# Attention and mixture of experts in one kernel: when blocks are prepared, when a chunk's rows and weights are requested, and which banks the last tiles use

### Which function is being tuned?

```python
def _attn(q_in, k_in, v_in, wq, bq, wk, bk, wv, bv, wo, bo, causal):
    Q = (q_in @ wq + bq).reshape(Bq, Sq, H, HD)          # K and V alike
    scores = jnp.einsum('bqhd,bkhd->bhqk', Q, Kp) / jnp.sqrt(jnp.float32(HD))
    if causal:
        scores = jnp.where(mask, scores, -jnp.inf)
    a = jax.nn.softmax(scores, axis=-1)
    return jnp.einsum('bhqk,bkhd->bqhd', a, V).reshape(Bq, Sq, Dm) @ wo + bo

def _moe(x, rw, rb, w1, b1, w2, b2):
    router_weights = jax.nn.softmax(xf @ rw + rb, axis=-1)
    topw, topi = jax.lax.top_k(router_weights, K)        # K = 2 of E = 8
    topw = jax.nn.softmax(topw, axis=-1)
    h = jax.nn.gelu(jnp.einsum('td,edf->etf', xf, w1) + b1[:, None, :], approximate=False)
    eo = jnp.einsum('etf,efd->etd', h, w2) + b2[:, None, :]
    return jnp.einsum('etd,te->td', eo, combine)         # combine: topw at topi

x = _layernorm(x + _attn(x, x, x, ..., True), ln1_g, ln1_b)
x = _layernorm(x + _attn(x, encoder_output, encoder_output, ..., False), ln2_g, ln2_b)
x = _layernorm(x + _moe(x, ...), ln3_g, ln3_b)
```

### What does the change do?

Four things change. Self attention's block 0 is prepared in slots -5 to -3 (before: -4 to -2), block 1 in -2 to 0 (before: 0 to 2), block 2 in 1 to 3 (before: 4 to 6), and the late weights and the expert weights are requested at the ends of slots 1 and 3 (before: both at the start of slot 0). TensorE's first work waits for the first loads, no longer for the cast of the constants. A chunk opens in the same slot, but its first tile runs one slot later, and its weights and rows are requested at the opening or, where a buffer is in use by tiles of that slot or later, at the tile that stands three tiles (weights) or two pairs (rows) ahead, across chunks. Tiles in slots after the end of attention use two banks in turn for `up`, for the copied result and for the turned rows.

```diff
+def prepared_from(b):
+    return (-5, -2, 1)[b] if b < 3 else 4 * (b - 1)
+
+def prepared(slot, d):
+    return next((Block(b) for b in range(NBLK) if prepared_from(b) + d == slot), None)
...
-MOE0 = [SCATTER[c] + -(-2 * NT[c] // scatters_in(SCATTER[c])) + 1 for c in range(CHUNKS)]
+OPEN = [SCATTER[c] + -(-2 * NT[c] // scatters_in(SCATTER[c])) for c in range(CHUNKS)]
+MOE0 = [o + 2 for o in OPEN]
...
+        self.tail = TILE_SLOT[m] > ATTENTION_END
+        self.settled = m >= 2 and TILE_SLOT[m - 2] > ATTENTION_END
...
+FIRST_OF = {Tile(m).pair: m for m in reversed(range(NMOE))}
+
+def weights_after(m):
+    n = m + WB - 1
+    return Tile(n) if n < NMOE and OPEN[Tile(n).c] <= TILE_SLOT[m] else None
+
+def rows_after(m):
+    n = FIRST_OF.get(Tile(m).pair + XB - 1) if m == FIRST_OF[Tile(m).pair] else None
+    return Tile(n) if n is not None and OPEN[Tile(n).c] <= TILE_SLOT[m] else None
+
+def asked_at_open(slot):
+    for c in range(CHUNKS):
+        if OPEN[c] == slot:
+            own = range(FIRST_TILE[c], FIRST_TILE[c] + TILES_OF[c])
+            w = [Tile(m) for m in own if m < WB - 1 or TILE_SLOT[m - WB + 1] < slot]
+            r = [Tile(m) for m in own if m == FIRST_OF[Tile(m).pair] and (
+                Tile(m).pair < XB - 1 or TILE_SLOT[FIRST_OF[Tile(m).pair - XB + 1]] < slot)]
+            return w, r
+    return [], []
...
+        def turned_x(x):
+            return bank[:, ROW if x.tail and x.par else TURN, 2 * P:3 * P].bitcast(f16)
+
+        def expert_h(x):
+            return bank[:, SC if x.tail and x.par else H_B, :]
+
+        def expert_y(x):
+            return bank[:, KEYS + x.par if x.tail else TURN, 3 * P:4 * P]
...
             def load_tile_weights(x):
+                sp.wait_ge(rows_ready, x.c + 1)
...
             def load_pair_rows(x):
+                sp.wait_ge(scattered[x.c], 16 * 2 * NT[x.c])
+                sp.wait_ge(cleared, 16 * CHUNKS)
...
             def slot(g):
-                if g == 0:
-                    load_late_weights()
-                    load_experts()
...
                 for x in tiles_in(g):
-                    if not x.half:
-                        if y := x.near(2 * XB - 2):
-                            load_pair_rows(y)
-                        if y := x.near(-2):
-                            store_pair(y)
-                    if y := x.near(WB - 1):
+                    if y := rows_after(x.m):
+                        load_pair_rows(y)
+                    if not x.half and (y := x.near(-2)):
+                        store_pair(y)
+                    if y := weights_after(x.m):
                         load_tile_weights(y)
...
-                if (c := chunk_opens(g)) is not None:
-                    x = Tile(FIRST_TILE[c])
-                    sp.wait_ge(rows_ready, c + 1)
-                    ...
-                    for d in range(WB - 1):
-                        load_tile_weights(x.near(d))
-                    sp.wait_ge(scattered[c], 16 * 2 * NT[c])
-                    sp.wait_ge(cleared, 16 * CHUNKS)
-                    for d in range(XB - 1):
-                        load_pair_rows(x.near(2 * d))
+                by_weights, by_rows = asked_at_open(g)
+                for x in by_weights:
+                    load_tile_weights(x)
+                for x in by_rows:
+                    load_pair_rows(x)
+                if g == 1:
+                    load_late_weights()
+                if g == 3:
+                    load_experts()
...
         def _(pe):
-            pe.wait_ge(cbf_ready, 2)
+            pe.wait_ge(first_in, 16 * FIRST_WEIGHTS)
...
             def turn_tile(x):
-                turn_free()
+                if x.tail and x.par:
+                    pe.wait_ge(*((tx_done, x.m - 1) if x.settled else (v_done[CROSS], NBLK)))
+                else:
+                    turn_free()
...
             def up(x):
-                    pe.wait_ge(h_done, x.m)
-                v = bank[:, H_B, :]
+                    pe.wait_ge(h_done, x.m - 1 if x.settled else x.m)
+                v = expert_h(x)
...
             def down(x):
-                turn_free()
+                if x.tail:
+                    pe.wait_ge(*((y_done, x.m - 1) if x.settled else (exp_done[CROSS], TILES)))
+                else:
+                    turn_free()
```

More of the change, by code:

```diff
@@ L212, in group_in @@
     return next((f for f in range(NBLK) if GROUP_SLOT[f] == slot), None)
-FIRST, END = -4, GROUP_SLOT[-1] + 6
+FIRST, END = -5, GROUP_SLOT[-1] + 6
 def routed_at(slot, d):
@@ L355, in build @@
         SC, KEYS, O_B, TURN, ROW, H_B = 0, 2, 4, 5, 6, 7
-        turned_o, turned_y, expert_y = [bank[:, TURN, P * k:P * k + P] for k in (0, 1, 3)]
-        turned_x = bank[:, TURN, 2 * P:3 * P].bitcast(f16)
+        turned_o, turned_y = [bank[:, TURN, P * k:P * k + P] for k in (0, 1)]
+        def turned_x(x):
[4 more added lines that the diff above has]
+            return bank[:, KEYS + x.par if x.tail else TURN, 3 * P:4 * P]
         q_scr = [[dram(f"q_scr{a}{p}", [P, 4, BT], f16) for p in range(2)] for a in range(2)]
@@ L501, in load_tile_weights @@
             def load_tile_weights(x):
+                sp.wait_ge(rows_ready, x.c + 1)
+                if x.m == 0:
+                    sp.wait_ge(zeroed, ZEROED)
+                    sp.wait_ge(moe_kept, 16 * KEPT)
                 row = sp.value_load(tile_row[x.c][0:1, x.k:x.k + 1], min_val=0, max_val=(E - 1) * P)
@@ L535, in slot @@
                     clear_rows(c)
+                self_b = prepared(g - 1, 1)
                 before_t, before_s = divmod(g - 1, 4)
-                self_b, cross_b = Block(before_t + 1), Block(before_t - 1)
-                if before_s == 1 and self_b.exists():
+                cross_b = Block(before_t - 1)
+                if self_b:
                     send_q(SELF, self_b)
@@ L563, in slot @@
                     fetch_k(CROSS, cross_b)
-                if (c := chunk_opens(g)) is not None:
-                    x = Tile(FIRST_TILE[c])
-                    sp.wait_ge(rows_ready, c + 1)
-                    if c == 0:
-                        sp.wait_ge(zeroed, ZEROED)
-                        sp.wait_ge(moe_kept, 16 * KEPT)
-                    for d in range(WB - 1):
-                        load_tile_weights(x.near(d))
-                    sp.wait_ge(scattered[c], 16 * 2 * NT[c])
-                    sp.wait_ge(cleared, 16 * CHUNKS)
-                    for d in range(XB - 1):
-                        load_pair_rows(x.near(2 * d))
+                by_weights, by_rows = asked_at_open(g)
[7 more added lines that the diff above has]
+                    load_experts()
             load_tokens(SELF, Block(0))
@@ L806, in copy_turned @@
                 act.wait_ge(tx_ready, x.m + 1)
-                act.activation(xT[x.par][:, :], turned_x, ACT.Copy).then_inc(tx_done, 1)
+                act.activation(xT[x.par][:, :], turned_x(x), ACT.Copy).then_inc(tx_done, 1)
             def gelu(x):
@@ L813, in gelu @@
                     act.wait_ge(y_ready, x.m - 1)
-                act.activation(hid[x.par][:, :, :].rearrange("p c t -> p (c t)"), bank[:, H_B, :], ACT.Gelu,
+                act.activation(hid[x.par][:, :, :].rearrange("p c t -> p (c t)"), expert_h(x), ACT.Gelu,
                                scale=1 / W1_SCALE).then_inc(h_done, 1)
@@ L821, in copy_y @@
                     act.wait_ge(y_out[x.yb], 16 * (x.pair // YB))
-                act.activation(y_t[x.yb][:, x.half, :], expert_y, ACT.Copy).then_inc(y_done, 1)
+                act.activation(y_t[x.yb][:, x.half, :], expert_y(x), ACT.Copy).then_inc(y_done, 1)
             def tile_step(x):
@@ L832, in slot @@
                 t, s = divmod(g, 4)
-                sa, ca = Block(t + 1), Block(t - 1)
+                ca = Block(t - 1)
                 tiles = tiles_in(g)
@@ L857, in slot @@
                     tile_step(x)
[L858 to L865, removed]
+                if s == 0 and ca.exists():
+                    act.wait_ge(inT_ready[CROSS], ca.times(1, 1))
+                if sa := prepared(g, 0):
+                    turned(SELF, sa)
+                if s == 0 and ca.exists():
+                    turned(CROSS, ca)
+                if sa := prepared(g, 1):
                     act.wait_ge(k_ready[SELF], sa.times(1, 1))
@@ L868, in slot @@
                     high(SELF, sa, k_ready, k_hi, k_hl, bk, k_out, 1)
[L869 to L875, removed]
+                sa = prepared(g, 2)
+                if sa:
+                    act.wait_ge(v_ready[SELF], sa.times(1, 1))
+                if s == 2 and ca.exists():
+                    high(CROSS, ca, q_ready, q_hi, q_hl, bq, q_out)
+                if sa:
+                    v_high(SELF, sa)
                 if s == 3 and ca.exists():
@@ L1120, in final_norm, with low_parts @@
                 last.then_inc(f_norm, 1)
-            def low_parts(s, sa, ca):
-                if s == 1 and sa.exists():
+            def low_parts(g):
+                t, s = divmod(g, 4)
```

(68 more changed lines are left out.)

### What did one profiled run look like?

How to read it: one execution, slowest core, us unless ns; L and a number is a source line. 1 busy time by engine, 2 the same in 40 slices (tenths; PEclk the granted TensorE clock), 3 DMA queues, 4 the chain that set the end, 5 groups by cost and what they waited for, 6 DMA issues and landing times. The chain is left out here.

```text
span 859.8 us, 21405 instructions
## 1 busy us (share of the span) xinstructions
PE 583.1 (68%) x7898; PEld 457.1 (53%) x7898; DVE 483.5 (56%) x1319; ACT 472.4 (55%) x857; POOL 402.2 (47%) x611
## 2 busy tenths in 40 slices
PE   2576767577378889498877976886785777488300
PEld 1343455344267667376665755765674667477200
DVE  4467696677657787278988773677631014124021
ACT  1235444333369989389987974876753355244100
POOL 7132233236414448147554861556582216474364
PEclk9987687776889999699999997999887899799755
DMA  4624456722526464356644633645553478578110
GB/s 101 177 81 140 133 160 199 237 76 75 145 94 190 144 179 146 116 156 184 177 125 148 200 108 127 189 126 171 155 181 105 145 229 255 182 254 265 60 37 24
DMA packets 144518, 128.91 MB, mean 150 GB/s; under 512 B 12608, under 2 KB 125904, under 8 KB 144416
## 3 DMA queue, kind: packets, MB, share of 16 engines
q1 hardware_dynamic: 139360, 116.80, 45.3%
q0 software_dynamic: 5056, 10.76, 4.3%
HBM read 89.37 MB, written 40.24 MB: 151 GB/s over the span
## 5 line engine op out<-in xcount | busy, mean ns | idle before, releaser
L945 DVE TENSOR_REDUCE row_max<-bank 128x16 bf16<-128x1024 f32 x64 | 78.3, 1224 | 115.8 <-PE bank L1292 115.2
L659 POOL TENSOR_TENSOR prob_lo<-probT,prob_hi 128x384 f16<-128x384 f32 x64 | 71.2, 1112 | 119.7 <-ACT prob_hi L773 119.2
L1410 PE MATMUL bank<-w_in,w_hl 128*128 128x128 f32 x792 | 116.8, 293 | 0.0
L1410 PEld LDWEIGHTS bank<-w_in,w_hl 128*128 128x128 f32 x792 | 102.6, 203 | 0.4
L1340 PE MATMUL bank<-consts,o_n 128*128 128x64 f32 x256 | 47.5, 315 | 69.1 <-DVE o_n L964 60.4
L682 POOL DMA_INDIRECT w_hl<-ys,pos x64 | 63.7, 995 | 55.0 <-DMA ys<-w_hl 31.8
L770 ACT ACTIVATE probT<-bank 128x1024 f32<-128x1024 f32 x64 | 65.6, 1024 | 37.4 <-PE bank L1316 36.9
L1399 PE MATMUL bank<-xT,w_in 128*128 128x128 f16 x1188 | 85.1, 223 | 0.0
L1340 PEld LDWEIGHTS bank<-consts,o_n 128*128 128x128 f32 x256 | 39.0, 219 | 83.1 <-issue 54.9
L668 POOL DMA_INDIRECT xs<-x_hl,pos x64 | 67.7, 1058 | 32.4 <-issue 18.0
L1380 PE MATMUL bank<-ident_f,xs_tile 128*128 128x128 f16 x198 | 28.5, 227 | 77.7 <-DMA xs_tile<-xs 51.8
(11 more groups left out here) (149 smaller groups left out, 1587.4 us busy)
## 6 DMA issues: line engine op xcount, KB each, us to landing
w_in<-w_scr SPq DMA_DIRECT2D x99, 512.0 KB, 3.9
q_scr<-q_hl SPq DMA_DIRECT2D x64, 128.0 KB
k_scr<-k_hl SPq DMA_DIRECT2D x64, 128.0 KB
q_st<-q_scr SPq DMA_DIRECT2D x32, 256.0 KB, 3.6
k_all<-k_scr SPq DMA_DIRECT2D x128, 64.0 KB, 2.5
xs_tile<-xs SPq DMA_DIRECT2D x47, 128.0 KB, 4.3
ys<-w_hl SPq DMA_DIRECT2D x47, 128.0 KB, 2.1
xs<-xs_tile SPq DMA_DIRECT2D x2, 1472.0 KB, 6.8
```

Of the source, the lines that this page charges most:

```text
L659: pool.tensor_tensor(p_lo[u.buf][:, h, :], probT[u.buf][:, h, :], p_hi[u.buf][:, h, :], ALU.subtract).then_inc(lo_second[u.kind], 1)
L945: dve.reduce_max(row_max[u.buf][:, :], bank[:, SC:SC + 2, :].rearrange("p a (h k) -> p (a h) k", k=S), AX.X).then_inc(max_done[a], 1)
L1410: last = pe.matmul(expert_y, hid[x.par][:, c, :], w2_t[x.wb][:, c, :], start=False, stop=c == FC - 1, skip_group_check=True)
```

### What were the times without the change?

| what | before |
|---|---|
| time, median of 3 runs | 862.97 us (854.73 to 866.02) |
| the profiled execution's own time | 861.59 us |
| its span in the profile | 859.8 us |
| TensorE matmuls busy | 583.1 us (68%) |
| VectorE, ScalarE, GpSimd busy | 483.5, 472.4, 402.2 us |
| granted TensorE clock, mean | 0.858 of full speed |
| moved by DMA | 128.91 MB |

### What was expected?

TensorE's in-order program was taken as the bound, stalled 51.8 us for chunks' first rows. Terms 16 + 21 + 6 + 5 = 48 us, kept as 44: 863 - 44 = 819 us, 8 times in 10 between 802 and 842.

### Did it help?

The kernel now needs 4.9% less time.

The changed kernel takes 818.35 us (median of 10 runs, 812.12 to 819.82); the kernel before, run beside it, 857.29 us (median of 10, 854.68 to 866.02). The ratio is 0.9511, with a 95% interval from 0.9474 to 0.9548.

What follows compares the result with a forecast made beforehand.

Steps and rivals of the forecast that it cites:

- The main cause: TensorE's in-order program, where the change acts: it stood still five times, 51.8 us in all, for a chunk's first rows.
- Why the rows came late: At one chunk opening: weights requested only after the last chunk's buffers were released, rows behind them; TensorE waited 9.67 us.
- the last scatters: In the tail: they and the landing stay, so only 16 of some 19 us of waits counted as gain.
- The three waits in the shared stage: Three first-row waits, some 32 us, where TensorE is busy 418.23 of 560 us; other engines absorb part: 21 us gained.
- The two waits in the tail: Two first-row waits, some 19 us, with only TensorE's tiles on the path: 16 us gained.
- The second banks: Some 31 qualifying tiles: waits for the copied result, 20.4 us in 41 times, go away; 6 us counted.
- The step that failed: Second banks: about 0.5 us of waiting per tile removed over some 31 tiles, counted as 6 us in all.
- the DMA share of 0.73: In the last chunk: a quicker tile asks for more DMA, so the second banks were counted at only 6 us.
- The start: TensorE waits for loads alone, about 4 us sooner; with blocks 1 and 2 in emptier slots, 5 us together.
- The scheduling of blocks 1 and 2: Blocks 1 and 2 prepared in emptier slots; counted within the 5 us shared with the earlier start.
- The way to the other side: Queue stands at last scatters, queries and keys come late, stalls return one slot on: 852 us; no separate chance given.

### Why was the prediction right, and which of its terms were not?

The prediction was 819 us, between 802 and 842; 818.35 us was measured. The main cause is the one it named: TensorE, which works in order, stood still five times for the first rows of a chunk, 51.8 us in all; after the change 8.6 us of that wait are left. With the opening changed alone the kernel took 818.37 us, as much as with the whole change, and with the opening put back alone 859.24 us against 859.55 us before. That the time was met to 0.7 us is luck. The prediction took 44 us off 863 us, its median of 3 runs; over 10 runs the kernel before took 857.29 us, and the gain was 38.9 us. A gain forecast 5 us too large and a time before taken 6 us too high cancelled, and within the sum two terms came to nothing while another was too small.

**Why the rows came late: confirmed, apart from what held the queue and from the scatters.** The prediction read from the timeline that the rows were asked for behind three weight loads, and those only after the chunk before had released its buffers. The order is right. At the opening that it read, TensorE's last matmul ended at 658.32 us; the weights were asked for from 659.82 on, the rows at 662.51, and they were there at 667.99, so the wait of 9.67 us is 1.5 us up to the requests, 2.7 us of weight requests and 5.5 us of landing. But what SyncE stood at until then, 11.4 us long, was the store of the old chunk's results, waiting for ScalarE's copy of them; no wait for a weight buffer shows there. Of the three buffers two had been free since 646.6 and 652.6 us, only the third came free as late as 658.3.

The buffers hold the queue up once the first tile comes a slot later: with that, but all requests in one go, the kernel took 832.85 us; the three weight requests took SyncE 7.10 us at one opening, 4.5 of them waiting for a buffer, the rows stood behind them, and 21.0 us of waiting remained. So of about 41 us some 27 come from the extra slot and 14 from asking, on top of it, for each tile as its buffer comes free; no run has the second without the first, nor the rows ahead of the weights. The Trainium skill, page "DMA: Bandwidth & Descriptors", section "Anatomy of one DMA — SWDGE (gpsimd) path", says in its account of a DMA issued by GpSimd that semaphore waits are waited out by the issuing sequencer ahead of dispatch, and not by the DMA engines; the requests here are SyncE's, and the trace agrees for them, with the 4.5 us of waiting among those 7.10 us before the rows' request could follow. What the prediction had wrong is that it held the last scatters for a limit in the tail: the last one was issued at 728.41 us, the rows asked for at 741.56.

**The three waits in the shared stage: 21 us counted, 25 to 29 us measured.** The prediction let the other engines absorb a third of 32 us, as TensorE is busy there only 418.23 of 560 us. From unit 22, ahead of all openings, to the end of the third chunk's last matmul the trace of before takes 434.1 us and that of after 405.5, so 28.6 us were gained. The traces of the opening changed alone (405.1 us) and of the whole change with one bank (409.0 us) say the same, and that of the opening put back alone (434.4 us) is as before. A busy share of 75% was little slack: the other engines hang on TensorE's next instruction. VectorE, for one, waited 115.2 us for TensorE's scores before, up to 16.3 us at a time, and 73.5 us after, up to 5.6:

```profile
DVE row_max L945 <- PE bank L1292: 115.2, 41, 16.3
```

```profile
DVE row_max L992 <- PE bank L1339: 73.5, 38, 5.6
```

**The two waits in the tail, where tiles run alone: 16 us counted, 16 measured.** From the end of the third chunk's last matmul to tile 60 the difference between the two traces grew by 4.5 us, from tile 79 to tile 83 by 11.5 us.

**The second banks: 6 us counted, nothing measured.** With one bank per use and the rest of the change the kernel took 818.85 us, known to some 4 us. The step that failed is that some 31 tiles would each come quicker by 0.2 of the 0.5 us that they waited for the copied result. That wait did go, from 20.4 to 8.0 us, but `up` then waited 16.3 us, and the last chunk kept its pace, 2.73 us per tile before and 2.68 after. With half of the weight bytes left out after the attention, two banks brought 2.20 us per tile and one bank 2.64. The landing of the weights was the next limit, only just behind the one removed; the prediction saw the DMA share of 0.73 and took off too little for it. The profile names ScalarE's copy of the turned rows as the releaser of most of the new waits, but the copy was not it. At tile 86 (start us, us, engine, instruction, idle before) the copy ended at 717.89 us and `up` started at 721.76:

```profile
717.51 0.38 ACT L855 ACTIVATE xT<-bank 128x256 f16<-128x256 f16 x1
721.76 0.39 PE L1448 MATMUL bank<-chosen_biases,b_all 128*128 128x128 f16 x4 [1.27 <-ACT xT L855]
```

The weights of that tile, asked for at 715.89, landed 5.8 us later, at 721.67. In the tail's waits of `up` of 0.2 us and more for which the trace has the landing, ten in all, `up` starts 0.09 us behind it each time, and 1.2 to 3.9 us behind the copy.

**The start: 5 us counted, 1.3 us lost at the first unit.** TensorE did start 4.1 us sooner, at 6.34 instead of 10.46 us. But the first block's keys were fetched at 20.59 us instead of 20.63, since they go through DRAM: sent there from 14.25 us on and not from 17.76, they had landed there no sooner. And preparing block 1 ahead of slot 0 put TensorE behind VectorE's low part of block 0's values (v_lo), which came at 21.63 us, as VectorE waited in order 7.33 us for loads that GpSimd asks for, the last of them the layer norm's offset. The two timelines show this; no run took one of these waits away, so how much each costs stays open. The scheduling of blocks 1 and 2 has no measurable worth in these runs.

**The way to the other side.** The prediction feared 852 us, with SyncE standing at its wait for the scatters and holding back the queries and keys. Among SyncE's waits neither trace has one for a scatter, and of the stalls only 8.6 us are left, 4.6 at the first opening and 3.4 at the fourth.

### What carries over to other kernels?

When an engine waits for a load, compare the time of the request with the time at which the data were ready: here they had been ready for many microseconds, and the request stood in an in-order queue behind a store that waited for the old stage's last result, and behind the weight requests. Ask for each piece at the point where its own buffer comes free, across the border of a stage, and give the consumer other work in between. A wait that is removed is worth only the distance to the next limit; where two lie close together, test the change with the other one eased as well, or its worth can't be seen.

### What did the runs show of the hardware?

A standstill costs more than its own length. Windows around the last opening of the kernel before (stretch, us, busy times, TensorE clock, DMA share, GB/s), the wait first:

```profile
737.40:747.00 9.60, 0.00 (x0) 0.00 (x0) 2.02 (x9) 0.28 (x1) 4.67 (x5) 0.75 0.76 245
747.00:752.40 5.40, 4.32 (x29) 3.72 (x30) 0.00 (x0) 1.05 (x3) 0.00 (x0) 0.50 0.11 32
752.40:757.80 5.40, 4.27 (x56) 3.97 (x54) 0.00 (x0) 2.73 (x6) 4.00 (x6) 0.99 0.57 141
```

In the 5.4 us after the wait the granted clock was 0.50, that is 1.2 GHz, and in the next 5.4 us 0.99, that is 2.4 GHz. The same two groups of matmuls, eight of `down` (L1410) and twelve of `up` (L1399), in the one stretch and then in the other (start us, us):

```profile
748.08 2.02 PE L1410 MATMUL bank<-w_in,w_hl 128*128 128x128 f32 x8
751.18 1.45 PE L1399 MATMUL bank<-xT,w_in 128*128 128x128 f16 x12
753.63 0.83 PE L1399 MATMUL bank<-xT,w_in 128*128 128x128 f16 x12
754.36 1.11 PE L1410 MATMUL bank<-w_in,w_hl 128*128 128x128 f32 x8
```

An estimate from these rows is (2.02 - 1.11) + (1.45 - 0.83) = 1.5 us lost in these two groups alone, on top of the 9.69 us of waiting; this opening gave back 11.5 us. At the same opening after the change the clock stays at 1.00:

```profile
702.00:706.90 4.90, 4.18 (x54) 4.02 (x54) 2.07 (x9) 2.12 (x6) 3.32 (x4) 1.00 0.92 302
```

The Trainium skill, page "TensorE: Matmul & The Clock Gate", section "What's actually happening", gives 1.2 GHz for an idle TensorE and 2.4 GHz for a busy one; the trace agrees, with 0.50 and 0.99.

A weight tile of half the size did not land in half the time. In the last chunk 512 KB took 4.5 us from issue to landing after the change (median, window 709 to 751 us), and 256 KB 3.3 us with halved weights and two banks (window 694 to 732 us):

```profile
w_in<-w_scr SPq DMA_DIRECT2D x15, 512.0 KB, 4.5
```

```profile
w_in<-w_scr SPq DMA_DIRECT2D x18, 256.0 KB, 3.3
```

In the runs with one bank the same medians were 5.0 us (whole, window 717 to 760 us) and 3.1 us (halved, 713 to 755 us). The DMA engines were less busy with half of the bytes (share 0.77, and not 0.92, with two banks), so part of the difference can be less queueing.
